# Turning the last two heads' probabilities on TensorE instead of by DMA transpose, with the last projections by parts and the last store in halves

## The edit

The probabilities of heads 126 and 127 are no longer split and then turned by DMA. TensorE transposes their fp32 blocks into a work bank in three jobs of 3, 3 and 4 blocks, ScalarE writes the high part from PSUM, scaled, and VectorE writes the low part from PSUM. In every projection the matmuls with `mt_h` come first, for all four tiles, and those with `mt_l` after them, each with a wait of its own. The last batch's store goes out in two halves.

```diff
+BY_TENSOR, BLOCKS = 2, ((0, 3), (3, 6), (6, 10))
+BLOCK_STEPS = ((4, 5, 6), (4, 4, 5))
...
+    HEAD_COUNT = BATCH * HEADS
+    BY_DMA = HEAD_COUNT - BY_TENSOR
+    for i, steps in enumerate(BLOCK_STEPS):
+        timed += [(TILES * (BY_DMA + i) + s, ("probsT", BY_DMA + i, part)) for part, s in enumerate(steps)]
     timed.sort(key=lambda job: job[0])
...
-            sp.wait_ge(s_result, 2 * BATCH)
-            sp.dma_start(out[(BATCH - 1) * SEQ:BATCH * SEQ, :].rearrange("(t p) d -> p t d", p=P), gate[:, :, :]) \
-                .then_inc(s_stored, 16)
+            for half in range(2):
+                sp.wait_ge(s_result, 2 * BATCH - 1 + half)
+                first = (BATCH - 1) * SEQ + half * SEQ // 2
+                sp.dma_start(out[first:first + SEQ // 2, :].rearrange("(t p) d -> p t d", p=P),
+                             gate[:, 2 * half:2 * half + 2, :]).then_inc(s_stored, 16)
...
+                elif kind == "probsT":
+                    h, (lo, hi) = b, BLOCKS[at]
+                    act.wait_ge(s_mix, h + 1)
+                    ins = act.activation(turned[:, h % 4, lo:hi, :],
+                                         ps[:, 0:(hi - lo) * P].rearrange("p (a c) -> p a c", c=P), ACT.Copy,
+                                         scale=P_SCALE)
...
+                elif kind == "probsT":
+                    h, (lo, hi) = b, BLOCKS[at]
+                    ins = dve.scalar_tensor_tensor(turned[:, h % 4, SPAN + lo:SPAN + hi, :],
+                                                   ps[:, 0:(hi - lo) * P].rearrange("p (a c) -> p a c", c=P),
+                                                   P_SCALE, turned[:, h % 4, lo:hi, :], ALU.mult, ALU.subtract)
...
+                    if h is not None and h >= BY_DMA and part == 1:
+                        dve.wait_ge(s_probs, 4 + TILES * h + TILES)
+                        dve.reciprocal(inv_sums[:, h % 4, :], sums[:, h % 2, :]).then_inc(s_inv, 1)
...
+                elif kind == "probsT":
+                    h, (lo, hi) = b, BLOCKS[at]
+                    pe.wait_ge(s_probs, 4 + TILES * h + at + 2)
+                    for i in range(lo, hi):
+                        ins = pe.transpose(ps[:, (i - lo) * P:(i - lo + 1) * P], probs[:, h % 2, i * P:(i + 1) * P],
+                                           ident[:, :])
...
-                    pe.wait_ge(*left(number["mixedT", b, j]))
+                    pe.wait_ge(s_work_hi, number["mixedT", b, j] + 1)
                     if j == 0:
                         pe.wait_ge(s_out, 2 * b + 2)
-                    for t in range(TILES):
-                        rows = slice(t * P, (t + 1) * P)
-                        ins = three(out_bank[t // 2][:, t % 2 * DIM:(t % 2 + 1) * DIM], mt_h[:, j % 2, rows],
-                                    mt_l[:, j % 2, rows], keep["wo_h"][:, j, :], keep["wo_l"][:, j, :],
-                                    j == 0 and t % 2 == 0, j == PAIRS - 1 and t % 2 == 1)
-                        if j == PAIRS - 1 and t % 2 == 1:
-                            ins.then_inc(s_projected, 1)
+                    for low in range(2):
+                        if low:
+                            pe.wait_ge(*left(number["mixedT", b, j]))
+                        for t in range(TILES):
+                            a = (mt_l if low else mt_h)[:, j % 2, t * P:(t + 1) * P]
+                            for w in (keep["wo_h"], keep["wo_l"])[:2 - low]:
+                                ins = pe.matmul(out_bank[t // 2][:, t % 2 * DIM:(t % 2 + 1) * DIM], a, w[:, j, :],
+                                                start=(j == 0 and t % 2 == 0 and w is keep["wo_h"] and not low),
+                                                stop=(j == PAIRS - 1 and t % 2 == 1 and low == 1))
+                            if j == PAIRS - 1 and t % 2 == 1 and low:
+                                ins.then_inc(s_projected, 1)
                 h = head_at(s, MIX)
                 if h is not None:
-                    pe.wait_ge(s_hi_turned[h % 2], 16 + 16 * (h // 2 + 1))
-                    pe.wait_ge(s_lo_turned[h % 2], 16 + 16 * (h // 2 + 1))
+                    if h < BY_DMA:
+                        pe.wait_ge(s_hi_turned[h % 2], 16 + 16 * (h // 2 + 1))
+                        pe.wait_ge(s_lo_turned[h % 2], 16 + 16 * (h // 2 + 1))
+                    else:
+                        pe.wait_ge(*left(number["probsT", h, len(BLOCKS) - 1]))
```

More of the change, by code:

```diff
@@ L761, in attend @@
     freed = [sum(job[0] not in BY_SCALAR for job in jobs[:n + 1]) for n in range(len(jobs))]
-    HEAD_COUNT = BATCH * HEADS
     def left(n):
@@ L851, in _ @@
                     n = HEADS * b + h
[L852 to L858, removed]
+                    if n < BY_DMA:
+                        sp.wait_ge(s_mix, n + 1)
+                        sp.wait_ge(s_hi, 2 * (n + 1))
+                        sp.dma_start_transpose(turned[:, h % 4, 0:SPAN, :], split[:, h % 2, 0, :]) \
+                            .then_inc(s_hi_turned[h % 2], 16)
+                        sp.wait_ge(s_lo, 4 + 2 * (n + 1))
+                        sp.dma_start_transpose(turned[:, h % 4, SPAN:2 * SPAN, :], split[:, h % 2, 1, :]) \
+                            .then_inc(s_lo_turned[h % 2], 16)
                     if h == STORE_HEAD and b > 0:
@@ L873, in _ @@
                             .then_inc(s_residual, 16)
-            sp.wait_ge(s_result, 2 * BATCH)
-            sp.dma_start(out[(BATCH - 1) * SEQ:BATCH * SEQ, :].rearrange("(t p) d -> p t d", p=P), gate[:, :, :]) \
-                .then_inc(s_stored, 16)
+            for half in range(2):
[3 more added lines that the diff above has]
+                             gate[:, 2 * half:2 * half + 2, :]).then_inc(s_stored, 16)
             sp.wait_ge(s_xs, 32 * BATCH)
-            sp.wait_ge(s_stored, 16 * BATCH)
+            sp.wait_ge(s_stored, 16 * (BATCH + 1))
         @block.gpsimd
@@ L967, in _ @@
                     h = head_at(s, LAG_H[part])
-                    if h is not None:
+                    if h is not None and h < BY_DMA:
                         act.wait_ge(s_probs, 4 + TILES * h + TILES - 1 + part)
```

## What the kernel has to compute

```python
# hidden_states x: (8, 512, 256) fp32; 16 heads, 128 + 64 query/key features, latents of 64
xn = layernorm(x)
q = rmsnorm(xn @ q_a_w.T) @ q_b_w.T              # heads, rope on the last 64 features
c_kv, k_rope = split(xn @ kv_a_w.T)
kv = rmsnorm(c_kv) @ kv_b_w.T
scores = einsum('bhqd,bhkd->bhqk', q_full, k_full) * SCALING
attn = softmax(where(causal, scores, finfo.min))
s = einsum('bhqk,bhkd->bhqd', attn, v) ... @ o_w.T
g = silu(ffn(xn))                                # 8 experts
out = x + s * g
```

## Where the time went without the edit

| what | before |
|---|---|
| median of 3 runs | 1026.79 us (1026.68 to 1027.99) |
| the profiled execution's own time | 1025.53 us |
| its span | 1023.7 us |
| PE busy | 970.3 us (95%) |
| DVE busy | 887.7 us (87%) |
| ACT busy | 774.4 us (76%) |
| POOL busy | 594.2 us (58%) |
| transposes by DMA (turned<-split) | 256, median 3.5 us from issue to landing |

### Its profile

The page is one execution under the profiler, slowest core; times in us unless marked ns, Lnnn a source line. Parts: engine busy times, 40 slices in busy tenths (PEclk is TensorE's granted clock), DMA queues, the critical chain, the costliest instruction groups (busy, mean ns, idle before and its releaser), DMA issues.

```text
span 1023.7 us, 26318 instructions
## 1 busy us (share of the span) xinstructions
PE 970.3 (95%) x9207; PEld 871.2 (85%) x9207; DVE 887.7 (87%) x2298; ACT 774.4 (76%) x2071; POOL 594.2 (58%) x761
## 2 busy tenths in 40 slices
PE   5999999987999999999999999999999999999985
PEld 4888888875798999899889888998998998888874
DVE  6978787756799999999998999999899999999983
ACT  3454444424898888898888898888888988988881
POOL 3323242213787588658676875787497668665320
PEclk9999999998999999999999999999999999999996
DMA  9685747311568867866787678668867976767894
GB/s 313 192 249 157 230 152 221 109 47 46 83 113 168 148 104 135 177 130 112 150 159 138 125 138 171 113 130 172 137 108 129 185 137 125 137 125 125 148 151 100
DMA packets 405170, 148.12 MB, mean 145 GB/s; under 512 B 347312, under 2 KB 398896, under 8 KB 405040
## 3 DMA queue, kind: packets, MB, share of 16 engines
q1 hardware_dynamic: 404128, 146.06, 68.7%
q10 hardware_dynamic: 912, 0.39, 0.1%
HBM read 45.75 MB, written 16.78 MB: 61 GB/s over the span
## 4 chain that ended last, share of the span: by engine, by line
PE 62%; DVE 7%; ACT 4%; issue 2%; POOL 1%; DMA 1%; SPq 0%; POOLq 0%; DVEq 0%
PE bank L1063 32%; PE bank L1095 13%; PE bank L1149 9%; PE bank L1101 5%; DVE split L1049 4%; PE bank L1105 2%; DVE probs L1021 2%; ACT probs L962 2%; ACT split L971 1%; DMA turned<-split 1%; ACT q_tok L945 0%; PE bank L1081 0%; POOL q_tok L798 0%; PE bank L1083 0%; POOL q_turn L792 0%
## 5 line engine op out<-in xcount | busy, mean ns | idle before, releaser
L962 ACT ACTIVATE probs<-probs,neg_max 128x128 f32<-128x128 f32 (+3 forms) x512 | 290.9, 568 | 42.3 <-DVE neg_max L1021 39.7
L1021 DVE CUSTOM_DVE_ANT_0 probs<-bank,mask 128x128 f32<-128x128 f32 (+3 forms) x512 | 248.4, 486 | 51.1 <-PE bank L1063 41.3
L1049 DVE SCALAR_TENSOR_TENSOR split<-probs,split 128x768 f16<-128x768 f32 (+1 forms) x256 | 274.2, 1071 | 0.5 <-ACT split L971 0.5
L1063 PE MATMUL bank<-keyt_h,qt_h 128*128 128x256 f32 (+2 forms) x512 | 193.8, 379 | 15.9 <-DVE neg_max L1021 14.9
L792 POOL TENSOR_TENSOR q_turn<-q_tok,cos 128x256 f32<-128x256 f32 x124 | 119.7, 965 | 151.0 <-ACT q_tok L945 135.3
L971 ACT ACTIVATE split<-probs 128x768 f16<-128x768 f32 (+1 forms) x256 | 189.1, 739 | 0.0
L1063 PE MATMUL bank<-keyt_h,qt_l 128*128 128x256 f32 (+2 forms) x512 | 166.5, 325 | 0.0
L1063 PE MATMUL bank<-keyt_l,qt_h 128*128 128x256 f32 (+2 forms) x512 | 165.7, 324 | 0.0
L1149 PE MATMUL bank<-lat,turned 128*128 128x64 f16 x3840 | 135.7, 194 | 4.6 <-issue 4.5
L1149 PEld LDWEIGHTS bank<-lat,turned 128*128 128x128 f16 x3840 | 120.6, 98 | 11.3 <-issue 5.4
L798 POOL TENSOR_TENSOR q_tok<-q_turn 128x256 f32<-128x256 f32 x124 | 120.7, 974 | 9.7
(11 more groups left out here) (128 smaller groups left out, 2427.8 us busy)
## 6 DMA issues: line engine op xcount, KB each, us to landing
w_in<-in_L_ffn_w SPq DMA_DIRECT2D x16, 1024.0 KB, 7.3
xs<-xt_scratch SPq DMA_DIRECT2D x16, 512.0 KB, 5.3
x_in<-in_L_attn_hidden_states SPq DMA_DIRECT2D x8, 512.0 KB, 5.1
xt_scratch<-xt_h SPq DMA_DIRECT2D x8, 512.0 KB, 5.5
xt_scratch<-xt_l SPq DMA_DIRECT2D x8, 512.0 KB, 6.8
z_scratch<-z SPq DMA_DIRECT2D x16, 256.0 KB, 3.9
turned<-split SPq DMA_TRANSPOSE x256, 3.5
gate<-z_scratch SPq DMA_DIRECT2D x8, 512.0 KB, 4.6
```

The costliest lines, as they stand in the source:

```text
L962: act.activation(span, span, ACT.Exp, scale=-1.0, bias=neg_max[:, t:t + 1], accum_out=sums[:, h % 2, t:t + 1]).then_inc(s_probs, 1)
L1021: dve.tensor_tensor_reduce(out=probs[:, h % 2, home(t)], in0=score_bank[s % 2][:, 0:N], in1=mask[:, SEQ - N:SEQ], scale=-SCALE, scalar=-NE ...
L1049: dve.scalar_tensor_tensor(split[:, h % 2, 1, cols], probs[:, h % 2, cols], P_SCALE, split[:, h % 2, 0, cols], ALU.mult, ALU.subtract).the ...
L1063: ins = pe.matmul(ps, a, w, start=(first and i == 0), stop=(last and i == 2))
```

## Expected

The prediction took the kernel's end as the bound, its chain waiting on head 127's 6.42 us DMA transpose. Its terms summed to a gain of 0.7 to 5.2 us; leaning slow gave 2.2, so 1024.6 us, range 1022.0 to 1026.6.

## On the chip

The edit saved 0.53% of the run time.

The change made the kernel faster: 1021.54 us, median of 6 runs (1020.65 to 1024.35), against 1027.32 us for the kernel before in 6 runs (1025.75 to 1029.14). The ratio is 0.9947, with a 95% interval of 0.9931 to 0.9964, a gain of 5.4 us (3.7 to 7.1). The profiled execution took 1022.83 us, its span is 1021.0 us.

The account below looks back on a forecast made before the run.

Parts of the forecast that it names:

- the 6.42 us of a transpose of head 127: End of the kernel: the DMA transpose takes 6.42 us before anything is released; the change removes that wait.
- The sum ahead of the last mix: From head 127's transposes to its mix: on-chip work put that mix's start near 1007.8, 2.6 us earlier.
- the lean to TensorE's slow rate: Choice of 2.2 us from 0.7 to 5.2, because TensorE still idles about 2 us before mix 126.
- two cases: TensorE's rate at the kernel's end: 30 matmuls take 1.03 or 1.77 us, total gain 0.7 to 5.2 us.
- the full-rate case: Kernel's end at TensorE's fast rate: last mix 2.6 us earlier, parts behind gain about 2 more; 5.2 us in all.
- the slow case: Kernel's end at TensorE's slow rate: stretch grows by 2.4 us, last mix starts only 0.2 earlier; 0.7 us in all.
- The smaller terms: Last projection and store: by parts starts 0.7 us earlier but gains nearly nothing; halved store may save 0.5.

## Review

### Why the prediction was wrong

The prediction was faster by 2.2 us, 1024.6 us, with a range of 1022.0 to 1026.6. The kernel came out at 1021.54 us, 5.4 us faster (3.7 to 7.1). The direction and the mechanism were right; the size was off by more than half, and the time lies below the range.

**The main cause is the turn by TensorE itself.** With the turn alone, the projections and the store as before, the kernel gained 4.3 us (3.0 to 5.5) of the 5.4. With the projections by parts and the halved store alone, the DMA transposes still there, the ratio was 0.9991 (0.9979 to 1.0003), and the chain still held a transpose of 6.39 us. What went away is the wait at the end: before, the last mix (head 127) started 6.1 us behind the issue of its second transpose (1010.38 - 1004.29), and TensorE stood idle 2.28 us ahead of the mix before it and 1.65 us ahead of this one. The two mixes, kernel before:

```profile
1004.26 1.76 PE L1149 MATMUL bank<-lat,turned 128*128 128x64 f16 x30 [2.28 <-issue]
...
1010.38 1.76 PE L1149 MATMUL bank<-lat,turned 128*128 128x64 f16 x30 [1.65 <-issue]
```

**What the wait consisted of.** The prediction took the 6.42 us of a transpose of head 127 as given. That one is the high part's; the mix waited for the low part, issued at 1004.29 and landed 6.0 us later. The transposes of the heads just before landed in 3.3 to 3.4. So part of the wait hung on the residual load of 512 KB issued just ahead of these two: with only that load issued one head earlier and nothing else changed, they landed in 3.6 and 5.3 us, and the kernel gained 2.5 us (1.2 to 3.7). By the times nearly half of the gain was to be had without the turn; by that kernel's one trace it was 1.7 us, half of it a higher clock behind the last mix. The two gains cannot simply be added, since with the turn the load also goes out directly behind the transposes of head 125 (at 1000.63 in the trace after).

**The sum ahead of the last mix was right at the full rate.** It had the start of the last mix 2.6 us earlier, by way of ScalarE, VectorE, the pair's turn, a mix and a projection. In the trace it is 2.8 us earlier, and the pieces are those of the forecast: 0.6 us on ScalarE, 0.7 on VectorE, then 0.63, 1.04 and 1.49. Of the 3.0 us behind it, which the sum put at about 2 and 0.5 for the store, some 1.9 are the full clock (0.7 each in the mix and the last projection, 0.5 in the pair's turn), 0.8 the store and 0.3 the new order of the projection.

**The step that failed is the lean to TensorE's slow rate.** The prediction priced two cases, 5.2 us at the full rate and 0.7 at the slow one, and leaned to the slow one because TensorE would idle about 2 us before the next to last mix. It did idle 1.83 us there, ahead of the turn of the pair that directly precedes that mix. But in all five traces with the turn that mix still ran at the full rate, 1.04 us for 30 matmuls, and in three of the five the granted clock stayed at 1.00 to the last matmul. In the kernel before it had fallen to 0.50 after four microseconds with 1.36 busy, and stayed there to the end. So the time lies near the full-rate case: 5.2 forecast for it, 5.8 by the traces, 5.4 by the times.

**Where the clock did fall, it fell later than the slow case had it.** In the execution of the turn alone whose trace shows it falling in the last two projections, the start of the last mix still moved by 0.6 us, where the sum gave 0.2, and the whole stretch to the end of the span by 1.7, where it gave 0.7 with a halved store that this kernel does not have. The fall took in the two projections; the pair's turn and the mixes, which the prediction also put at the slow rate, ran at 0.63, 1.04 and 1.14 us.

**What decides whether the clock falls stays open.** The changed kernel held 1.00 at the end. The same TensorE program with the store in one piece fell to 0.60 in the 4 us around the projection of the next to last pair. The old order of the projections, with its wait of 0.53 us, fell once, with the whole store, and stayed at 1.00 once, with the store in halves. So neither the order nor that wait decides it, and chance from execution to execution is the likely reading: the six executions of the changed kernel had mean granted clocks from 0.989 to 0.995 over the whole span, though where in it they differ is not on record.

One rival was not tested: both traces that fell have the whole store, and the three that held (one of them with that wait filled) have the halves. The stores are issued only behind the last projection, so no way from them to the clock is seen, but five traces cannot tell this from chance.

From the mix of head 126 on, the fall cost 1.2 us up to the last mix (4.30 against 3.08) and, less 0.8 for the store, 0.9 behind it; with the new order of the projections it cost 1.1 (3.48 against 2.37) and 0.5. Neither a forecast of "slow" nor of "fast" was to be had from one trace; the mean of the two, about 3 us, would have been the better point, with a range that held both. The Trainium skill, "TensorE: Matmul & The Clock Gate", Part 1, says that the number of matmuls at the lower rate varies from run to run of the same kernel. It says so of a kernel's start; these pairs of traces show the like at an end, in kernels that differ only in their store.

**The smaller terms.** The halved store was put at 0.5 us. It measures 0.8 in the trace: SyncE's last wait, for the landing, falls from the first of these lines (kernel before) to the second (kernel after).

```profile
SPq L878 <- DMA out<-gate: 2.6, 1, 2.6
```

```profile
SPq L887 <- DMA out<-gate: 1.8, 1, 1.8
```

By the times it does more: with the turn, the ratio is 0.9940 with the halves and 0.9958 without in the old order of the projections, and 0.9947 against 0.9961 in the new one, 1.8 and 1.4 us, though the intervals overlap. A clock that falls more often with the whole store would account for the rest; that is not shown.

The projection by parts was put at nearly nothing. For the last projection that is right: it starts 0.7 us earlier, straight behind mt_h, but with ten matmuls ahead of the first gate instead of six only 0.3 us are left (2.11 us from mt_h to the gate, against 2.37 in the old order, both at the full clock). What the sum took for granted is that the projection before it does not wait for mt_l, which it owes to the new order: from the mix of head 126 to the last mix it is 2.37 us (1008.29 to 1010.66) against 3.08 in the old order, in the kernel with the turn and the halved store:

```profile
1004.41 1.04 PE L1181 MATMUL bank<-lat,turned 128*128 128x64 f16 x30
...
1007.49 1.05 PE L1181 MATMUL bank<-lat,turned 128*128 128x64 f16 x30
```

In the time nothing is to be seen of these 1.0 us: 0.9947 with the parts and 0.9940 without, the turn and the halved store in both, and 0.9961 against 0.9958 with the whole store. The new order acts on all 64 projections, and the three traces with it reached the turn of the last pair but two at 995.2 to 997.7, the six without it at 992.9 to 995.7; whether the body pays for the end was not settled.

**A page that pointed the right way.** The Trainium skill, "VectorE: DVE Perf Modes", Rules for kernel authors, advises TensorE for a 128x128 transpose where PSUM will do as its destination, and the DMA otherwise. The end of this kernel agrees: four fp32 blocks took 0.64 us on TensorE, and ScalarE and VectorE needed 0.60 and 0.69 us more to take and split them, against about 6 us from the issue of the last DMA transpose to the mix that reads it.

### What to carry to other kernels

At the end of a kernel a DMA is on the path with its whole latency, where in the body the same transfer is hidden: an on-chip route that costs more engine time can win there. Whether it would pay in the body was not tested. Before replacing a slow last DMA, look at what was issued just ahead of it, as moving one unrelated load gained 2.5 us (1.2 to 3.7) against the 5.4 of the whole change. Where TensorE's granted clock can go either way in a short stretch, price both ways and put the forecast between them; one trace does not say which comes.

### What the runs showed of the hardware

- TensorE's granted clock can differ where TensorE's program does not: in two kernels that differ only in the last store, the stretch of the last two projections showed 0.82, 0.75 and 0.68 in successive 4 us of one trace and 1.00 throughout in the other.
- The issue of a DMA transpose on SyncE took 2.82 us where a 512 KB load and another transpose had been issued just ahead of it, and 1.50 us with the load moved; issues of 2.63 to 2.70 us were also seen without a load beside them.
- The two DMA transposes issued right behind that 512 KB load landed in 6.4 and 6.0 us. With the load moved they landed in 3.6 and 5.3, and the two that then stood behind it in 4.9 and 3.9, against 3.3 and 3.4 before.
- A store of 256 KB landed in 2.1 us where one of 512 KB took 2.9.
